# Two dense stages of a graph network rebuilt: folded query weights, seven tails per transpose, three buffers, sums read in place

### Which function is being tuned?

```python
h   = relu(agg0 + (x @ Ws0 + bs0))           # agg0: the sums over edges, divided by the sum of the weights, 8 heads
q   = h @ Wq1 + bq1                          # query of a node
key = (h @ Wk1 + bk1)[src] + edge_attr @ We1 # its product with q is the score of an edge
...                                          # softmax by destination, weighted sums of value rows
out = x + agg1 + (h @ Ws1 + bs1)             # agg1 uses Wv1, bv1 and We1 on the summed rows
```

### What does the change do?

`fold_stage`: Wq1 and the folded key weights are multiplied once, and so are the biases. Per batch, one set of 7 matmuls of 145 columns gives the skip rows and the tails as rows; the 7 tails (7 x 17 = 119 columns) are turned in one transpose; two matmuls give `main`. The matmuls by Wq1 and the separate tail matmuls are gone. The denominators of all 98 tiles are inverted at the start. Buffers of loads and stores are triple, and the loads of a batch are issued behind the stores of the batch that held the buffer. `output_stage`: the sums are read where they lie, the denominators of all tiles are inverted at the start, the 7 tails are turned in one transpose, each tail matmul takes 119 rows against weights that are zero outside the 17 rows of its tile, the results of a batch land in two groups, and TensorE turns the next batch before it multiplies this one. 14 small loads fill the padded weights. The tails get a DRAM tensor of their own.

```diff
+        skip = sb(g, ph, "skip2", [P, XB, ROWS_B, D])
+        x1 = sb(g, ph, "x12", [P, XB, ROWS_B, D])
+        den = sb(g, ph, "den2", [P, NODE_TILES, HEADS])
+        h = sb(g, ph, "h2", [P, XB, ROWS_B, D])
+        hT = sb(g, ph, "hT2", [P, 2, ROWS_B, P])
+        main = sb(g, ph, "query_main", [P, XB, ROWS_B, P])
+        tail_rows = sb(g, ph, "tail_rows", [P, 2, ROWS_B, TAIL])
+        tail = sb(g, ph, "query_tail", [TAILS, XB, P])
...
                 if has(n, BATCHES):
-                    D_["product_read"].wait(sp, n - 2)
-                    if not isinstance(n, int) or n >= 2:
-                        sp.wait_ge(stored[u], (n - 2) * 32 + (64 - 32 * u))
-                    sp.dma_start(skip[:, u], rows_of(g.skip1_rows, n)).then_inc(loaded[u], 16)
-                    sp.dma_start(x1[:, u], rows_of(g.x1_rows, n)).then_inc(loaded[u], 16)
-                k, v = n - 1, (u - 1) % 2
+                    D_["hidden"].wait(sp, n)
+                    sp.dma_start(rows_of(g.h2_rows, n), h[:, n % XB]).then_inc(stored[n % XB], 16)
+                k = n - 1
                 if has(k, BATCHES):
-                    D_["hidden"].wait(sp, k)
-                    sp.dma_start(rows_of(g.h2_rows, k), h[:, v]).then_inc(stored[v], 16)
                     D_["product_read"].wait(sp, k)
-                    sp.dma_start(rows_of(g.skip2_rows, k), x1[:, v]).then_inc(stored[v], 16)
+                    sp.dma_start(rows_of(g.skip2_rows, k), x1[:, k % XB]).then_inc(stored[k % XB], 16)
                     D_["query_done"].wait(sp, k)
-                    tiles = g.query_cols[ds(k * ROWS_B, ROWS_B), :, :].rearrange("t c n -> c t n")
-                    sp.dma_start(tiles[0:D], main[:, v]).then_inc(stored[v], 16)
-                    sp.dma_start(tiles[D:ACC_W], tail[:, v]).then_inc(stored[v], 16)
-            rolled(sp, BATCHES, 2, 1, step)
-            for v in range(2):
-                sp.wait_ge(stored[v], 64 * BATCHES // 2)
+                    sp.dma_start(g.query_cols[k * ROWS_B:(k + 1) * ROWS_B].rearrange("t c n -> c t n"), main[:, k % XB])\
+                      .then_inc(stored[k % XB], 16)
+                    sp.wait_ge(tail_done, k + 1)
+                    sp.dma_start(g.query_tails[k * ROWS_B:(k + 1) * ROWS_B].rearrange("t c n -> (t c) n"),
+                                 tail[:, k % XB]).then_inc(stored[k % XB], 16)
+                    if has(k + XB, BATCHES):
+                        load(k + XB)
+            for v in range(XB):
+                sp.wait_ge(stored[v], 64 * len(range(v, BATCHES, XB)))
...
+            V.tensor_copy(main_b[:], ps_z[1][:, 0:1])
+            V.tensor_copy(tail_b[:], ps_z[2][0:TAILS, 0:1]).then_inc(s_wdve, 1)
+            D_["extra"].wait(dve, 0)
+
+            for n in range(BATCHES + 1):
+                u = n % XB
                 if has(n, BATCHES):
...
                     V.tensor_scalar(h[:, u], h[:, u], 0.0, None, ALU.max).then_inc(D_["hidden"].sem, 1)
-
                     V.tensor_tensor(out=x1[:, u], in0=x1[:, u],
                                     in1=bs[:].unsqueeze(1).to_broadcast([P, ROWS_B, D]), op=ALU.add)\
                      .then_inc(D_["weighed"].sem, 1)
-                k, v = n - 1, (u - 1) % 2
+                k = n - 1
                 if has(k, BATCHES):
+                    v = k % XB
+                    D_["product"].wait(dve, k)
+                    dve.wait_ge(tail_turned, k - 1) if k >= 2 else None
+                    for c, (a, b) in enumerate(groups):
+                        i = V.tensor_copy(tail_rows[:, k % 2, a:b], rows_in(c)[:, :, D:ACC_W])
+                    i.then_inc(tail_read, 1)
                     D_["weighed"].wait(dve, k)
-                    D_["product"].wait(dve, k)
-                    V.tensor_tensor(out=x1[:, v], in0=x1[:, v], in1=ps_z[:, 0:ROWS_B], op=ALU.add)\
-                     .then_inc(D_["product_read"].sem, 1)
-            rolled(dve, BATCHES, 2, 1, step)
+                    for c, (a, b) in enumerate(groups):
+                        i = V.tensor_tensor(out=x1[:, v, a:b], in0=x1[:, v, a:b], in1=rows_in(c)[:, :, 0:D], op=ALU.add)
+                    i.then_inc(D_["product_read"].sem, 1)
 
...
+            for n in range(BATCHES + 1):
+                if has(n, BATCHES):
+                    D_["hidden"].wait(pe, n)
+                    D_["turned_sb"].wait(pe, n - 1)
+                    for j in range(ROWS_B):
+                        i = T_.transpose(ps_h[:, j], h[:, n % XB, j], ident[:])
+                    i.then_inc(D_["turned"].sem, 1)
+                k = n - 1
+                if has(k, BATCHES):
+                    pe.wait_ge(tail_read, k + 1)
+                    if k >= 1:
+                        pe.wait_ge(tail_done, k)
+                    T_.transpose(ps_t[0:TAILS, 0:P], tail_rows[:, k % 2].rearrange("p j c -> p (j c)"), ident[:])\
+                      .then_inc(tail_turned, 1)
+                if has(n, BATCHES):
+                    D_["turned_sb"].wait(pe, n)
+                    D_["product_read"].wait(pe, n - 1)
+                    for j in range(ROWS_B):
+                        i = T_.matmul(rows_in(j // 3)[:, j % 3], hT[:, n % 2, j], rows_w[:], start=True, stop=True)
+                    i.then_inc(D_["product"].sem, 1)
+                    D_["query_done"].wait(pe, n - 1)
+                    for a, b in HALVES:
+                        i = T_.matmul(flat(ps_c, a, b), query_w[:], flat(hT[:, n % 2], a, b), start=True, stop=True)
+                    i.then_inc(D_["folded"].sem, 1)
 
         @block.scalar
         def _(act):
-            act.wait_ge(s_wdve, 1)
-
-            def step(n, u):
+            act.wait_ge(s_wdve, 3)
+            for n in range(BATCHES + 1):
                 if has(n, BATCHES):
                     D_["turned"].wait(act, n)
-                    D_["product"].wait(act, n - 1)
-                    S_.activation(hT[:], ps_h[:, 0:ROWS_B], ACT.Copy).then_inc(D_["turned_sb"].sem, 1)
-                k, v = n - 1, (u - 1) % 2
+                    D_["folded"].wait(act, n - 2)
+                    S_.activation(hT[:, n % 2], ps_h[:, 0:ROWS_B], ACT.Copy).then_inc(D_["turned_sb"].sem, 1)
+                k = n - 1
                 if has(k, BATCHES):
-                    D_["folded"].wait(act, k)
-                    if not isinstance(k, int) or k >= 2:
-                        act.wait_ge(stored[v], (k - 2) * 32 + (64 - 32 * v))
-                    S_.activation(main[:, v], ps_c[:, 0:ROWS_B], ACT.Copy)
-                    S_.activation(tail[:, v], ps_q[0:TAIL, 0:ROWS_B], ACT.Copy).then_inc(D_["query_done"].sem, 1)
+                    act.wait_ge(tail_turned, k + 1)
+                    if k >= XB:
+                        all_stored(act, k - XB)
+                    S_.activation(tail[:, k % XB], ps_t[0:TAILS, 0:P], ACT.Identity, bias=tail_b[:])\
+                      .then_inc(tail_done, 1)
                 if has(n, BATCHES):
-                    D_["q_turned"].wait(act, n)
-
-                    S_.activation(qT[:], ps_q[:, 0:ROWS_B], ACT.Identity, bias=bq[:], scale=-D ** -0.5)\
-                      .then_inc(D_["q_turned_sb"].sem, 1)
-            rolled(act, BATCHES, 2, 1, step)
```

In `output_stage`:

```diff
-        den = sb(g, ph, "den3", [P, 2, ROWS_B])
-        sT = sb(g, ph, "sT", [P, ROWS_B, P])
-        tT = sb(g, ph, "tT", [TAIL, ROWS_B, P])
+        rest = sb(g, ph, "rest", [P, XB, ROWS_B, D])
+        den = sb(g, ph, "den3", [P, NODE_TILES])
+        tails = sb(g, ph, "tails3", [P, NODE_TILES, TAIL])
+        sT = sb(g, ph, "sT", [P, 2, ROWS_B, P])
+        tT = sb(g, ph, "tT", [TAILS, 2, P])
         wv = sb(g, ph, "wv", [P, D])
...
+            sp.wait_ge(s_wdve, 1)
+            for j in range(ROWS_B):
+                k = j * TAIL
+                sp.dma_start(wt[k:k + EDGE_DIM, j], t["L1_gnn_We1"]).then_inc(s_w, 16)
+                sp.dma_start(wt[k + EDGE_DIM:k + TAIL, j], row_of(t["L1_gnn_bv1"])).then_inc(s_w, 16)
+            load(1)
+            load(2)
+            for n in range(BATCHES):
+                evac.wait(sp, 2 * n + 1)
+                sp.dma_start(rows_of(t["out"], n), rest[:, n % XB]).then_inc(stored[n % XB], 16)
+                if has(n + XB, BATCHES):
+                    load(n + XB)
+            for v in range(XB):
+                sp.wait_ge(stored[v], 16 * len(range(v, BATCHES, XB)))
 
...
+            V.tensor_scalar(den[:].unsqueeze(2), acc[:, 0:NODE_TILES, ACC_W - 1:ACC_W], DEN_EPS, None, ALU.add)\
+             .then_inc(D_["den"].sem, 1)
+            D_["den"].wait(dve, 0)
+            V.reciprocal(den[:], den[:]).then_inc(D_["extra"].sem, 1)
+            D_["extra"].wait(dve, 0)
+            for n in range(BATCHES):
+                dve.wait_ge(loaded[n % XB], (n // XB + 1) * 16)
+                for c, (a, b) in enumerate(HALVES):
+                    D_["product"].wait(dve, 2 * n + c)
+                    for j in range(a, b):
+                        k = n * ROWS_B + j
```

(208 more changed lines are left out.)

31 lines of the change are left out of this document (15 added, 16 removed).

### What does the profiler show before the change?

How to read it: one execution, slowest core, us unless ns; L and a number is a source line. 1 busy time by engine, 2 the same in 40 slices (tenths; PEclk the granted TensorE clock), 3 DMA queues, 4 the chain that set the end, 5 groups by cost and what they waited for, 6 DMA issues and landing times. The chain is left out here.

```text
span 7775.0 us, 172563 instructions
## 1 busy us (share of the span) xinstructions
PE 5932.8 (76%) x37309; PEld 4155.9 (53%) x37309; DVE 4784.0 (62%) x14388; ACT 3450.7 (44%) x7692; POOL 4475.9 (58%) x4707
## 2 busy tenths in 40 slices
PE   4555656666655787887888878875789999999998
PEld 3455555555632555555555555543455555666666
DVE  4444555556655888888888888862444455555552
ACT  2233333333433555555555555541344444444441
POOL 0777777777712666655555544420577777777740
PEclk6777888889876888888888888886899999999995
DMA  2334444444445555555554444434445555555542
GB/s 82 85 82 83 84 86 86 88 90 91 91 121 151 144 141 136 135 131 130 126 126 121 123 121 118 118 94 121 109 109 113 115 118 118 122 122 123 120 91 62
DMA packets 1265911, 860.46 MB, mean 111 GB/s; under 512 B 637234, under 2 KB 1156368, under 8 KB 1264888
## 3 DMA queue, kind: packets, MB, share of 16 engines
q1 hardware_dynamic: 1089720, 437.53, 24.2%
q0 software_dynamic: 175168, 411.90, 22.5%
HBM read 779.46 MB, written 69.42 MB: 109 GB/s over the span
## 5 line engine op out<-in xcount | busy, mean ns | idle before, releaser
L728 POOL DMA_INDIRECT ring_multi<-kv_rows,src_cols x1564 | 1515.4, 969 | 1479.9 <-DVE kv L815 697.7
L1132 POOL DMA_INDIRECT ring_single<-h_rows,src_cols x1564 | 1479.7, 946 | 865.3 <-issue 469.4
L1132 POOL DMA_INDIRECT ring_pool<-pool_rows,src_cols x1564 | 1478.3, 945 | 683.2 <-issue 456.0
L935 PE MATMUL ps_e_multi<-w_edge,attrT 64*128 64x512 f32 x976 | 598.3, 696 | 426.2 <-DVE kv L815 365.0
L1235 PE MATMUL ps_s_pool<-ident,row_pool 128*128 128x128 f32 x1952 | 365.5, 319 | 710.2 <-ACT row_pool L1277 707.7
L1277 ACT ACTIVATE row_pool<-ring_pool 128x520 f32 x488 | 308.9, 633 | 1159.1 <-POOLq L1123 1152.1
L1199 DVE CUSTOM_DVE_ANT_0 masked_pool<-mask_pool,ps_s_pool,start_pool 128x512 f32<-128x512 bf16 x488 | 364.9, 748 | 625.3 <-PE ps_s_pool L1235 548.6
L1248 PE MATMUL ps_p_pool<-row_pool,probT_pool 128*128 128x129 f32 x3904 | 668.4, 326 | 55.6 <-DVE probT_pool L1212 55.4
L815 DVE TENSOR_TENSOR kv<-ring_multi,ps_e_multi 128x1024 f32<-128x1024 f32 x488 | 596.0, 1221 | 176.0 <-issue 160.3
L1235 PEld LDWEIGHTS ps_s_pool<-ident,row_pool 128*128 128x128 f32 x1952 | 253.9, 160 | 797.1 <-issue 764.3
L925 PE MATMUL ps_p_multi<-message_multi,onehot 128*128 128x136 f32 x3904 | 675.3, 328 | 0.8 <-issue 0.8
(11 more groups left out here) (216 smaller groups left out, 12042.4 us busy)
## 6 DMA issues: line engine op xcount, KB each, us to landing
dst_pool<-in_dst_rows SPq DMA_DIRECT2D x488, 128.0 KB
dst_multi<-in_dst_rows SPq DMA_DIRECT2D x488, 128.0 KB
dst_single<-in_dst_rows SPq DMA_DIRECT2D x488, 128.0 KB
query_multi<-query_parts SPq DMA_DIRECT2D x488, 96.0 KB
cols<-query_cols SPq DMA_DIRECT2D x488, 64.0 KB
ring_pool<-pool_rows,src_cols POOLq DMA_INDIRECT x1564
ring_multi<-kv_rows,src_cols POOLq DMA_INDIRECT x1564
ring_single<-h_rows,src_cols POOLq DMA_INDIRECT x1564
```

Of the source, the lines that this page charges most:

```text
L728: pool.indirect_dma_start(out=ring[:, u, j, :], out_offset=None, in_=rows, in_offset=bass.IndirectOffsetOnAxis(ap=g.src_cols[:, c:c + 1], ...
L935: T_.matmul(ps_e[:], attrT[:, u % 2], w_edge[:].rearrange("k j c -> k (j c)"), start=True, stop=True).then_inc(E["edge"].sem, 1)
L1132: pool.indirect_dma_start(out=ring[:, u, j, :], out_offset=None, in_=rows, in_offset=bass.IndirectOffsetOnAxis(ap=g.src_cols[:, c:c + 1], ...
```

### What were the times without the change?

| | us |
|---|---|
| median of 3 runs | 7774.57 |
| lowest and highest | 7767.42, 7775.0 |
| profiled execution, its own time | 7776.76 |
| span of its profile | 7775.0 |
| TensorE busy | 5932.8 (76%) |
| VectorE busy | 4784.0 (62%) |
| GpSimd busy | 4475.9 (58%) |
| ScalarE busy | 3450.7 (44%) |

### What did the forecast say?

It took a load-compute-store-load chain to bound the fold stage and TensorE, 89% busy at a 0.53 clock, the output stage. 7774.6 - 128 (fold) - 104 (output) = about 7542 us, range 7500 to 7605 us.

### Faster or slower?

Run time went down by 3.4%.

| | before | after |
|---|---|---|
| median, us | 7772.76 (4 runs) | 7505.16 (4 runs) |
| lowest and highest, us | 7767.42, 7775.0 | 7503.64, 7507.5 |
| ratio after / before | | 0.9657, 95% interval 0.964 to 0.9674 |
| span of the profiled execution, us | 7775.0 | 7503.9 |

A forecast was written before the change was run, and what follows sets the result against it.

The forecast's parts named there:

- Both stages stand alone, so their gain comes off the end one for one: Fold and output stages: the edge stages wait before and behind them, so time lost there comes off the end fully.
- A chain of load, compute, store and next load sets the fold stage, and three buffers shorten it: Fold stage: neither TensorE (56%) nor DMA (43%) is full; the chain sets the 19.6 us batch, three buffers shorten it.
- 10 us a batch, 128 us saved: Fold stage: 14 x 9.6 = 134 us saved, less 6 us of work done first, gives 128 us.
- The floor under it: Fold stage: transfers set the floor, 43% of 19.6 us, or 8.4 us a batch.
- The 6 us for multiplying weights and inverting denominators: Fold stage: cost of multiplying the weights and inverting all denominators first, 6 us taken off the 134 us saving.
- The combined weights drop a third of the TensorE work: Fold stage: combined weights drop about a third of the TensorE work.
- The 14 products stay at 0.72 us slow and 0.42 us fast: Output stage: 14 products a batch remain, each 0.72 us at the slow clock and 0.42 us at the fast one.
- The clock rises because there are no gaps and 119 rows: Output stage: clock expected to rise from 0.53 to the edge stage's 1.00; at 1.2 GHz only 34 us saved.
- 109 us for the stage: Output stage: 6.8 us a batch, 95 us, plus 14 us of head and end; 109 instead of 213, 104 us saved.
- Slower by a queue that serializes the loads behind the stores: Fold stage: SyncE's queue serializes transfers, say 22 us a batch; with a low last-stage clock, 7780 us; chance of slower 0.01.

### Why was the prediction right, and where its steps missed?

The measured 267.6 us have two separate causes of nearly equal size. In the fold stage (136.9 us in the profiles), a loop of load, compute, store and next load set the pace, and a third buffer let two batches share one pass of it: 100 us with the third buffer alone. In the output stage (128.6 us), each tail matmul of 17 rows between matmuls of 128 rows had held TensorE to a product every 0.72 us, mostly at half clock: 108 us when only those rows were filled up to 128, and 92 us lost when the tail matmuls of the changed kernel were cut back to 17 rows.

The prediction was 7542 us, range 7500 to 7605 us, against 7505.16 us measured. It lay 37 us high, and the measured time is 5 us above the lower end of the range. That it lies inside is in part luck: a product was taken as nearly twice too long, and a wait that the prediction did not have took back about 13 us. Without that wait the kernel would have come to about 7492 us (an estimate from these numbers), below the range.

- *Both stages stand alone, so their gain comes off the end one for one.* Held. The edge stage between them took 2076.7 us before and 2073.9 us after, and the two stages gave 136.9 + 128.6 = 265.5 of the 271.1 us by which the profiled spans differ.
- *A chain of load, compute, store and next load sets the fold stage, and three buffers shorten it.* The first half held. With the change in full but two buffers, a batch took 15.5 us behind the first ones, 10 of them waiting for loaded rows, and the kernel was 78 us slower than the changed one. With only the third buffer added to the kernel before, a batch took 11.5 us (19.4 before) and the kernel 7670.71 us. But the third buffer did not shorten the chain; it went from 15.3 to 19.8 us with the smaller work and from 19.4 to 23.0 us without it. VectorE starts batch n before it finishes batch n - 1, so the stores of n - 1 wait for the load of n. They free the buffer of n + 1 with two buffers and of n + 2 with three: one batch in a pass, or two.
- *10 us a batch, 128 us saved.* Nearly held: 9.5 us a batch behind the first ones, 8.9 us on average, and 136.9 us saved. The floor under it, 8.4 us of busy DMA engines a batch (0.43 of 19.6 us), held too: after the change they were 0.82 busy of 9.5 us, 7.8 us a batch. The 6 us for multiplying weights and inverting denominators were too many: from the first load to the first instruction on `h` it is 11.7 us instead of 10.1, since the inversion of all denominators (5.05 us) ran while the weights were loaded.
- *The combined weights drop a third of the TensorE work.* True (by the shapes in the kernels, from 4480 streamed columns a batch to 2935), and worth less than the buffers. From the first instruction on `h` to the first gather the fold stage took 269.1 us before. All of its change but the third buffer brought that to 209.5 us, the third buffer alone to 168.4 us, both to 130.6 us. That is 59.6 and 100.7 us by themselves and 138.5 us together, so 21.8 us are common to both. Without the third buffer the smaller work is a shorter pass of the same loop, 15.3 us instead of 19.4. The smaller matmuls were not run apart from the inverting ahead and the new form of the tail store.
- *The 14 products stay at 0.72 us slow and 0.42 us fast.* This is the step that failed. It took the product's time as a property of the clock alone and kept it, although the change fills the tail matmul from 17 to 119 rows. They became 0.43 us slow and 0.22 us fast. With the 17 rows put back into the changed kernel they were 0.72 us again and the kernel took 7597.36 us; with 128 rows in the kernel before they were 0.22 us and it took 7662.11 us. So TensorE needed 4.0 us a batch and not 6.8, which is 39 us over 14 batches.
- *The clock rises because there are no gaps and 119 rows.* The clock rose, to 1.00, but half of the reason was not needed. With 128 rows and the gaps of 1.79 us kept, it was 1.00; with 17 rows and no idle time of TensorE in the profile, it was 0.50 for 140 us. Filling the rows was enough by itself. The edge stage, taken as the model because TensorE never idles there, did not prove that idling was the point.
- *109 us for the stage.* Measured 84.0 us. The products would have allowed less: 14 x 4.0 us = 56 us, with 13 us of head and end 69 us. About 2 of the 15 us above that are the ten or so products of the first batch that still ran slow; the rest is a new wait the prediction did not see: from the sixth batch on VectorE waits for the loaded rows (32.3 us in all). A store and a load take 5.1 and 4.2 us at the median. With 1.9 us of VectorE that is about 11 us, and shared by three buffers it would be 3.7 us a batch (an estimate from these numbers), under the 4.0 us of TensorE. But SyncE issues in order: it waits until the store of one batch has landed, issues the load into that buffer, and only then issues the next store, whose batch VectorE had finished about 5 to 7 us earlier. So one store has to land in every batch, and stores followed each other every 5.7 us. The miss of the product and this wait have opposite signs, which is why the sum looked better than its step.
- *Slower by a queue that serializes the loads behind the stores.* The queue does order them that way, and in the output stage it sets the pace, with 5.7 us a batch against about 15 us for a batch before. In the fold stage a batch took 9.5 us, far from the 22 us that would have made the kernel slower.

The Trainium skill, TensorE: Matmul & The Clock Gate, section "HAM oscillation — how this bites in real kernels", ties the slow clock to waits between bursts of matmuls. By that rule the kernel with 17 rows and no idle time would have run at the fast clock; its trace shows 0.50, and the measurement decides.

The Trainium skill, TensorE: Matmul & The Clock Gate, section "LDWEIGHTS (loading the stationary operand)", says that a weight load takes as long for 32 rows as for 128, since only columns count. On the length of the load the traces agree: 0.50 us for the pair of 17-row loads and 0.50 us for the pair of 128-row loads at the slow clock. What differs is the time from one matmul to the next.

Two things stay open. Whether the clock follows the rows that are filled, or short pauses of the array around each change between 17 and 128 rows that the modelled matmul ends hide, was not separated: filling the rows removes both. A 17-row matmul does not bring the slow clock by itself: in the edge stage before, those of 512 columns took 1.05 of every 3.9 us at a clock of 1.00. And a stage with more buffers or with loads issued on another queue than the stores was not tried, so the 13 us of the new wait are read from the trace alone.

### What carries over to other kernels?

Before a matmul's time is moved from one design to another, look at its neighbours: a matmul of few rows between full ones can cost the full ones time too, and zero rows that make it full can be faster than the smaller product. For a stage in which no engine is full, write down the loop from one buffer's load to its next load and count the batches in one pass; the gain of a further buffer and of less work overlap, so do not add them. When the computing shrinks several times over, work out the transfer loop of the new stage as well, since it can be the next limit. Look then at the queue that issues it: where it waits for a landed store before it issues the next one, further buffers do not overlap the stores.

### What did the runs show of the hardware?

- Pairs of f32 matmuls of 128 columns, at 1.2 GHz (a granted clock of 0.50): 0.72 us from product to product when 17-row and 128-row ones alternate, 0.43 us when 119-row (or 128-row) and 128-row ones do. At 2.4 GHz: 0.42 and 0.22 us. Changing only the columns cost nothing: at 1.2 GHz transposes of 128 and of 17 columns, all of 128 rows, started 0.21 us apart in turn, and those of 128 columns alone 0.22 us apart.
- The granted clock was 0.50 over 140 us in which the profile shows TensorE busy without a break on 17-row and 128-row matmuls in turn, and 1.00 over 80 us with 128-row ones and a gap of 1.79 us in every batch of 6.7 us.
- A transfer of 448 KB took 4.2 us (load) and 5.1 us (store) from issue to landing at the median where the DMA engines were 0.53 busy, 3.7 and 4.6 us (two loads issued one behind the other) where they were 0.82 busy, and 3.6 us (load) and 2.7 us (store) in the kernel with 17 rows put back, where they were 0.25 busy.
